# A graph layer on one core: GpSimd waits at every third batch, with a third buffer behind it

## The chip, the cores and the metric

One core of a Trainium2 chip runs the whole kernel. The metric is the device time of one execution in microseconds: 4755.34 us before, the median of three runs (4750.17 to 4755.39).

## What is computed

The graph has 12,500 nodes of 128 features and 412,500 edges, sorted by destination. Cut to what matters:

```python
theta = x[dst] - x[src]
w = sigmoid(relu(theta @ W1 + b1) @ W2 + b2)
agg = segment_sum(w * theta, dst)
indeg = segment_sum(ones, dst)
x = layernorm(x + agg + indeg * (x @ W4 + b4))
```

## The kernel before

A table in HBM holds a row of 256 floats for each node, `x @ W1` beside `x`; it is made first. The edges are then taken in 461 batches of seven tiles of 128 edges, four batches to a chunk that shares one window of 128 destination nodes. For each batch GpSimd gathers the source rows (seven indirect DMAs, a ring of six batches); TensorE makes the destination's side by a one-hot product from `parts` ("own side", `ps_z`), two batches deep in PSUM; VectorE subtracts, weighs by W2, reduces to the logit, builds the second one-hot and scales the rows; TensorE adds the batch up into `ps_sum` with two buffers of one-hot and scaled rows. 22 batches spread over the loop have their rows gathered early, ahead of the table ("held"). GpSimd waits before each batch for its ring slot, and for the own side of the batch three back; TensorE makes an own side one batch ahead of the sum.

Of the kernel before, what the change touches and what calls it, by code (L numbers as in the profile page):

```python
# [11 lines left out]
P = 128  # L12
F = 128
# [8 lines left out]
BT = 7  # L22
# [6 lines left out]
SW = F + 2  # L29


RB = 6
SLOTS = 4
DB = 2

# [2 lines left out]

HELD = 22
EARLY = 3
PACE = {10: 12, 13: 18, 16: 24}
PAIRS = (BT + 1) // 2
# [48 lines left out]
def wait(eng, sem, value):  # L93

    if value > 0:
        eng.wait_ge(sem, value)


def build(nc, x, src, dst, W1, b1, W2, b2, W4, b4, x_cols, x_turned, src_tiles, dst_tiles, firsts, out):
    z = Sizes(x.shape[0], src.shape[0])  # L100
    with ExitStack() as ctx:
# [48 lines left out]
        parts = sb("parts", [P, 2 * NB, F], BF16)  # L150
        away = sb("away", [P, 2, BATCH], BF16)
        hot_ne = sb("hot_ne", [P, 2, BATCH], BF16)
        hot_en = sb("hot_en", [P, 2, BT, P])
        diff = sb("diff", [P, BT, F])
        logit = sb("logit", [P, 2, BT])
        scaled_x = sb("scaled_x", [P, 2, BT, SW])

        window = sb("window", [P, 3, F])
        winT = sb("winT", [P, 2, P])
# [384 lines left out]
        def windows_gpsimd(pool):  # L544
            for h, g in enumerate(z.held):
                if h <= EARLY:
                    pool.wait_ge(src_in[h], 16 if h < EARLY else 16 * (EARLY + 1))
                    pool.sem_inc(pool_gate, 1)
                if h in PACE:
                    pool.wait_ge(turned, PACE[h])  # L550
                    pool.sem_inc(pool_gate, 1)
                for t in range(BT):
                    ids = bass.IndirectOffsetOnAxis(ap=src_at[:, g * BT + t:g * BT + t + 1], axis=0)
                    nc.gpsimd.indirect_dma_start(held_x[:, h * BT + t, :], None, x, ids).then_inc(held_in, 16)  # L554
            wait_for_table(pool)
            pool.wait_ge(judged, 1)
            pool.sem_inc(pool_gate, 1)
            for n, g in enumerate(ringed):
                if n >= RB:
                    pool.wait_ge(scaled, ringed[n - RB] + 1)  # L560
                    pool.sem_inc(pool_gate, 1)
                if n >= 3:
                    pool.wait_ge(z_ready, ringed[n - 3] + 1)
                    pool.sem_inc(pool_gate, 1)
                for t in range(tiles_of(g)):
                    ids = bass.IndirectOffsetOnAxis(ap=src_at[:, g * BT + t:g * BT + t + 1], axis=0)
                    nc.gpsimd.indirect_dma_start(gath[:, slot_of(g) + t, :], None, table, ids)\  # L567
                        .then_inc(gathered[place[g] % RB], 16)


        def windows_tensor(pe):
            def own_side(g):
                b, buf = g % 2, g % (2 * NB)
                wait(pe, relu_ready, g - 1)
                pe.wait_ge(parts_in[buf], 16 * (g // (2 * NB) + 1))
                pe.wait_ge(hot_ready, g + 1)
                for t in range(tiles_of(g)):
                    last = nc.tensor.matmul(ps_z[b][:, t, :], hot_ne[0:WK, b, t * P:(t + 1) * P],  # L578
                                            parts[0:WK, buf, :], start=True, stop=True)
                last.then_inc(z_ready, 1)  # L580

            def carry(c):

                pe.wait_ge(carry_ready, c)
                pe.wait_ge(sums_out, c)
                nc.tensor.matmul(ps_sum[:, 0:SW], carry_sel[:, c % 2, :], sums[:, :], start=True, stop=False)  # L586

            def add_up(g):
                b = g % 2
                stop = g + 1 == end_of(chunk_of(g))  # L590
                pe.wait_ge(hot_en_ready, g + 1)
                pe.wait_ge(scaled, g + 1)
                pe.wait_ge(wgt_col_ready, g + 1)
                for t in range(tiles_of(g)):
                    last = nc.tensor.matmul(ps_sum[:, 0:SW], hot_en[:, b, t, :], scaled_x[:, b, t, :],  # L595
                                            start=(g == 0 and t == 0), stop=(stop and t == tiles_of(g) - 1))
                last.then_inc(summed, 1)

            def project_window(c):
                pe.wait_ge(window_in[c % 3], 32 * (c // 3 + 1))  # L600
                wait(pe, win_read, c)
                nc.tensor.matmul(ps_win[:, 0:2 * F], winT[:, c % 2, :], w14[:, :], start=True, stop=True)\  # L602
                    .then_inc(win_ready, 1)

            pe.wait_ge(w_in, 16 * 2)
            for k in range(z.groups):
                project_group(pe, k)
                if k == z.groups // 2:
                    pe.wait_ge(col_placed, 1)
                    project_window(0)  # L610
            pe.wait_ge(turn_copied, z.groups)
            check_tensor(pe)
            own_side(0)
            for g in range(all_batches):
                c, j = chunk_and_place(g)
                if g + 1 < all_batches:
                    own_side(g + 1)
                if j == 0 and c < last_chunk:
                    pe.wait_ge(hot_en_ready, g + 1)
                    project_window(c + 1)  # L620
                if j == 0 and c:
                    carry(c)
                add_up(g)
                if held_step(g):
                    h, q, step_no = held_step(g)
                    if step_no == 0:
                        turn_held(pe, h, q)
                    if step_no == 2:
                        project_held(pe, h, q)


        def windows_scalar(act):
# [21 lines left out]

            def gate(g):
                b, n = g % 2, tiles_of(g)
                wait(act, summed, g - 1)
                act.wait_ge(logit_ready, g + 1)
                nc.scalar.activation(ps_wgt(g), logit[:, b, 0:n], ACT.Sigmoid, bias=b2_col[:, :])\  # L659
                    .then_inc(wgt_ready, 1)  # L660
                nc.scalar.activation(scaled_x[:, b, 0:n, F], logit[:, b, 0:n], ACT.Sigmoid, bias=b2_col[:, :])\  # L661
                    .then_inc(wgt_col_ready, 1)

            def high(c):
# [15 lines left out]
                    mid(0)  # L680
            act.wait_ge(const_in, 16 * 6)
            act.wait_ge(base_ready, 2)
            for g in range(2):
                distance(g)
                one_hot(g)
            load_dst_rows(2)
            for g in range(all_batches):
                c, j = chunk_and_place(g)
                if j == 2 and c < last_chunk:
                    mid(c + 1)  # L690
                gate(g)
                if j == 1 and c < last_chunk:
                    high(c + 1)
                if g + 2 < all_batches:
                    distance(g + 2)
                    one_hot(g + 2)
                if g % DB == DB - 1 and (g + 3) // DB * DB + DB < all_batches:
                    load_dst_rows((g + 3) // DB + 1)
                if held_step(g):
                    h, q, step_no = held_step(g)  # L700
                    if step_no == 1:
                        copy_heldT(act, h, q)
                    if step_no == 3:
                        copy_held(act, h, q)
# [15 lines left out]
        def windows_vector(dve):  # L720
# [25 lines left out]
                v.tensor_reduce(logit[:, b, 0:n], diff[:, 0:n, :], AX.X, ALU.add).then_inc(logit_ready, 1)  # L746

            def one_hot_rows(g):
                b, n, lo = g % 2, tiles_of(g), g * BT
                wait(dve, summed, g - 1)  # L750
                v.tensor_tensor(hot_en[:, b, 0:n, :],  # L751
                                ps_col.rearrange("p (a n) -> p a n", a=1).to_broadcast([P, n, P]),
                                rel[:, lo:lo + n].rearrange("p (t a) -> p t a", a=1).to_broadcast([P, n, P]),
                                ALU.is_equal).then_inc(hot_en_ready, 1)

            def scale_rows(g):
                b, n = g % 2, tiles_of(g)
                rows = held_x[:, held_no[g] * BT:held_no[g] * BT + n, :] if g in held_no else \
                    gath[:, slot_of(g):slot_of(g) + n, F:2 * F]
                dve.wait_ge(wgt_ready, g + 1)  # L760
                v.tensor_tensor(scaled_x[:, b, 0:n, 0:F], rows,  # L761
                                ps_wgt(g).rearrange("p (t a) -> p t a", a=1).to_broadcast([P, n, F]), ALU.mult)\
                    .then_inc(scaled, 1)

# [89 lines left out]
            for g in range(all_batches):  # L854
                c, j = chunk_and_place(g)
                difference(g)
                weigh(g)
                if j == 2 and c < last_chunk:
                    low(c + 1)
                add_logit(g)  # L860
                if j == 1 and c < last_chunk:
                    take_window(c + 1)
                one_hot_rows(g)
                if j == 0 and c:
                    take_sums(c - 1)
                scale_rows(g)
                if j == 1 and c < last_chunk:
                    take_high(c + 1)
                if j == 1 and c:
                    finish_rows(c - 1)  # L870
# [278 lines left out]
```

## Time and profile before

| What | Value |
|---|---|
| Time, median of three runs | 4755.34 us |
| Profiled execution | 4802.18 us, its span 4800.4 us |
| GpSimd (POOL) busy | 3054.6 us, 64% |
| VectorE (DVE) busy | 2931.3 us, 61% |
| TensorE matmuls (PE) busy | 1967.7 us, 41% |
| ScalarE (ACT) busy | 1241.4 us, 26% |
| DMA | 695.14 MB, mean 145 GB/s |
| Granted TensorE clock, mean | 0.631 of full speed |

A share of busy time is an average over the whole span. No engine is busy all the time, so what matters is the idle time of each, and what ended it. A release named "remote" is one that the profile can put down to no engine or queue it knows.

### The profile page before, as it was taken

To read this page: it belongs to the slowest core of one execution; us is meant where nothing else is said; L and a number is where in the kernel's file an instruction comes from. 1 tells how busy PE (TensorE), PEld (TensorE's weight loads), DVE (VectorE), ACT (ScalarE), POOL (GpSimd) and SP (SyncE) were. 2 spreads that over 40 slices of the span, in tenths; PEclk is the share of its full clock that TensorE was granted. 3 is DMA by queue.
4 is the path that set the end of the run, shared out by engine and by line. 5 is a ranking of instruction groups with operands and counts; after the bars stand their busy time and mean duration, and the time that the engine had idled before them with its cause. 6 is when DMAs were issued, how large, how long until landed. Compare 5 with 4: busy or idle time off the path is not lost.

```text
span 4800.4 us, 43092 instructions
## 1 busy us (share of the span) xinstructions
PE 1967.7 (41%) x10791; PEld 1814.8 (38%) x10791; DVE 2931.3 (61%) x4882; ACT 1241.4 (26%) x2277; POOL 3054.6 (64%) x3229
## 2 busy tenths in 40 slices
PE   2134444443434444444443444444434444444434
PEld 2133334433333334433343434334334344333333
DVE  2046566666656666666665666666666666666666
ACT  0122222222222222222222222222222222222222
POOL 6666666666666666666666666666666666666665
PEclk6556666656666666566666665666666666666665
DMA  5544545554544545444555555545554554455453
GB/s 174 144 130 145 144 144 145 147 144 145 146 144 146 152 137 152 145 146 146 145 146 143 147 145 151 146 143 144 147 146 145 145 145 146 145 147 149 142 149 103
DMA packets 347031, 695.14 MB, mean 145 GB/s; under 512 B 128517, under 2 KB 216875, under 8 KB 346527
## 3 DMA queue, kind: packets, MB, share of 16 engines
q0 software_dynamic: 152240, 412.56, 31.2%
q10 hardware_dynamic: 44965, 214.31, 13.5%
q1 hardware_dynamic: 149578, 65.51, 5.2%
q8 instruction: 89, 1.46, 0.1%
q14 instruction: 159, 1.30, 0.1%
HBM read 666.86 MB, written 31.64 MB: 146 GB/s over the span
## 4 chain that ended last, share of the span: by engine, by line
DVE 52%; another core or an unknown queue 28%; issue 15%; PE 4%; DVEq 1%; DMA 0%; ACT 0%; SPq 0%; ACTq 0%
DVE diff L738 10%; DVE ps_z L732 10%; DVE scaled_x L761 9%; DVE logit L746 8%; DVE hot_en L751 5%; PE ps_sum L595 2%; DVE square L714 2%; DVE rstd L716 1%; DVE mix L795 1%; DVE y L797 1%; PE ps_z L578 1%; DVE stats L800 1%; DVE own L772 1%; DVE sums L767 1%
## 5 line engine op out<-in xcount | busy, mean ns | idle before, releaser
L567 POOL DMA_INDIRECT arena<-table,src_at x3069 | 2903.6, 946 | 1646.5 <-issue 890.1
L595 PE MATMUL ps_sum<-scaled_x,hot_en 128*128 128x130 f32 x6446 | 1400.1, 401 | 1764.8 <-DVE scaled_x L761 1100.9
L595 PEld LDWEIGHTS ps_sum<-scaled_x,hot_en 128*128 128x128 f32 x6446 | 1309.7, 307 | 1837.6 <-issue 1837.6
L732 DVE TENSOR_TENSOR ps_z<-ps_z,arena 128x896 f32<-128x896 f32 x439 | 480.9, 1095 | 1400.9 <-remote 1212.1
L659 ACT ACTIVATE ps_log<-logit,b_col 128x7 f32<-128x7 f32 x461 | 124.5, 270 | 3191.7 <-DVE logit L746 2032.7
L746 DVE TENSOR_REDUCE logit<-diff 128x7 f32<-128x896 f32 x461 | 499.4, 1083 | 37.1 <-issue 1.4
L738 DVE SCALAR_TENSOR_TENSOR diff<-ps_z,w_rows 128x896 f32<-128x896 f32 x461 | 502.6, 1090 | 15.8
L751 DVE TENSOR_TENSOR hot_en<-ps_win,rel 128x896 f32<-128x896 f32 x461 | 497.9, 1080 | 0.0
L652 ACT ACTIVATE hot_ne<-away,ones_col 126x896 bf16<-126x896 bf16 x461 | 479.8, 1041 | 43.3 <-issue 1.1
L644 ACT ACTIVATE away<-dst_rows,neg_ids 126x896 bf16<-126x896 int32 x461 | 473.9, 1028 | 2.6 <-issue 2.6
L761 DVE TENSOR_TENSOR scaled_x<-arena,ps_log 128x896 f32<-128x896 f32 x439 | 473.3, 1078 | 0.0
L602 PE MATMUL ps_win<-w,winT 128*128 128x256 f32 x230 | 136.6, 696 | 792.0 <-DVE hot_en L751 500.6
L578 PE MATMUL ps_z<-parts,hot_ne 126*128 126x128 bf16 x3223 | 359.7, 267 | 114.8 <-issue 109.8
L602 PEld LDWEIGHTS ps_win<-w,winT 128*128 128x128 f32 x230 | 56.6, 305 | 820.3 <-DVE hot_en L751 517.4
L578 PEld LDWEIGHTS ps_z<-parts,hot_ne 126*128 126x128 bf16 x3223 | 307.9, 126 | 139.4 <-issue 119.9
L554 POOL DMA_INDIRECT held_x<-in_x,src_at x154 | 150.5, 977 | 70.3 <-issue 51.3
L661 ACT ACTIVATE scaled_x<-logit,b_col 128x7 f32<-128x7 f32 x461 | 134.2, 291 | 0.1
L732 DVE TENSOR_TENSOR ps_z<-ps_z,held_u 128x896 f32<-128x896 f32 x22 | 24.2, 1099 | 158.1 <-remote 151.7
L586 PEld LDWEIGHTS ps_sum<-sums,carry_sel 128*128 128x128 f32 x228 | 74.9, 330 | 30.1 <-issue 10.7
L714 DVE SCALAR_TENSOR_TENSOR square<-rstd,neg_half 128x1 f32<-128x1 f32 x345 | 78.1, 226 | 12.3
L451 PE MATMUL ps_hid<-w,held_xT 128*128 128x128 f32 x308 | 75.4, 383 | 7.2 <-issue 7.2
L586 PE MATMUL ps_sum<-sums,carry_sel 128*128 128x130 f32 x228 | 72.4, 421 | 9.2 <-DVE sums L767 8.2
(87 smaller groups left out, 931.6 us busy)
## 6 DMA issues: line engine op xcount, KB each, us to landing
dst_rows<-in_dst ACTq DMA_DIRECT2D x230, 882.0 KB
arena<-table,src_at POOLq DMA_INDIRECT x3069
parts<-parts_of SPq DMA_DIRECT2D x461, 31.5 KB
parts_of<-stage SPq DMA_DIRECT2D x115, 96.0 KB
winT<-in_x_cols SPq DMA_DIRECT2D x115, 64.0 KB
window<-in_x SPq DMA_DIRECT2D x115, 64.0 KB
out<-yout SPq DMA_DIRECT2D x115, 64.0 KB
arena<-in_x_turned SPq DMA_DIRECT2D x25, 250.0 KB
```

The costliest lines, as they stand in the source:

```text
L567: nc.gpsimd.indirect_dma_start(gath[:, slot_of(g) + t, :], None, table, ids)\
L578: last = nc.tensor.matmul(ps_z[b][:, t, :], hot_ne[0:WK, b, t * P:(t + 1) * P], parts[0:WK, buf, :], start=True, stop=True)
L595: last = nc.tensor.matmul(ps_sum[:, 0:SW], hot_en[:, b, t, :], scaled_x[:, b, t, :], start=(g == 0 and t == 0), stop=(stop and t == tiles_ ...
L602: nc.tensor.matmul(ps_win[:, 0:2 * F], winT[:, c % 2, :], w14[:, :], start=True, stop=True)\
L644: nc.scalar.activation(away[0:WK, b, 0:n], dst_rows[0:WK, p % 2, lo:lo + n], ACT.Abs, bias=neg_ids[0:WK, g:g + 1]).then_inc(away_ready, 1)
L652: nc.scalar.activation(hot_ne[0:WK, b, 0:n], away[0:WK, b, 0:n], ACT.Relu, bias=ones_col[0:WK, :], scale=-1.0).then_inc(hot_ready, 1)
L714: link(v.scalar_tensor_tensor(square[:, :], rstd[:, :], rstd[:, :], neg_half[:, :], ALU.mult, ALU.mult))
L732: v.tensor_tensor(ps_z[b][:, 0:n, :], ps_z[b][:, 0:n, :], u, ALU.subtract).then_inc(z_read, 1)
L738: v.scalar_tensor_tensor(diff[:, 0:n, :], ps_z[b][:, 0:n, :], 0.0, w2_rows[:, :].rearrange("p (a f) -> p a f", a=1).to_broadcast([P, n, F] ...
L746: v.tensor_reduce(logit[:, b, 0:n], diff[:, 0:n, :], AX.X, ALU.add).then_inc(logit_ready, 1)
L751: v.tensor_tensor(hot_en[:, b, 0:n, :], ps_col.rearrange("p (a n) -> p a n", a=1).to_broadcast([P, n, P]), rel[:, lo:lo + n].rearrange("p ...
L761: v.tensor_tensor(scaled_x[:, b, 0:n, 0:F], rows, ps_wgt(g).rearrange("p (t a) -> p t a", a=1).to_broadcast([P, n, F]), ALU.mult)\
```

## The change

GpSimd's wait for the own side three batches back is kept at every third batch only. TensorE makes the own side two batches ahead of the sum, and projects the window of a chunk two ahead at the last batch of a chunk. The one-hot `hot_en` and the scaled rows get three buffers each, and the waits for them look back one batch more. ScalarE makes its one-hot three batches ahead. On VectorE the sums of a chunk are taken in the second batch of the next chunk, and the steps of the next window each one batch earlier. 21 batches are gathered early, not 22.

```diff
+SB = 3
-HELD = 22
+HELD = 21
...
-        hot_en = sb("hot_en", [P, 2, BT, P])
+        hot_en = sb("hot_en", [P, SB, BT, P])
...
-        scaled_x = sb("scaled_x", [P, 2, BT, SW])
+        scaled_x = sb("scaled_x", [P, SB, BT, SW])
...
-                if n >= 3:
+                if n >= 3 and n % 3 == 0:
                     pool.wait_ge(z_ready, ringed[n - 3] + 1)
                     pool.sem_inc(pool_gate, 1)
...
             def add_up(g):
-                b = g % 2
+                b = g % SB
...
-            own_side(0)
+            for g in range(2):
+                own_side(g)
+            project_window(1)
             for g in range(all_batches):
                 c, j = chunk_and_place(g)
-                if g + 1 < all_batches:
-                    own_side(g + 1)
-                if j == 0 and c < last_chunk:
+                if g + 2 < all_batches:
+                    own_side(g + 2)
+                if j == NB - 1 and c + 2 <= last_chunk:
                     pe.wait_ge(hot_en_ready, g + 1)
-                    project_window(c + 1)
+                    project_window(c + 2)
                 if j == 0 and c:
                     carry(c)
                 add_up(g)
...
             def gate(g):
-                wait(act, summed, g - 1)
+                wait(act, summed, g + 1 - SB)
...
-            for g in range(2):
+            for g in range(3):
                 distance(g)
                 one_hot(g)
...
-                if j == 2 and c < last_chunk:
+                if j == 1 and c < last_chunk:
                     mid(c + 1)
                 gate(g)
-                if j == 1 and c < last_chunk:
+                if j == 0 and c < last_chunk:
                     high(c + 1)
-                if g + 2 < all_batches:
-                    distance(g + 2)
-                    one_hot(g + 2)
-                if g % DB == DB - 1 and (g + 3) // DB * DB + DB < all_batches:
-                    load_dst_rows((g + 3) // DB + 1)
+                if g + 3 < all_batches:
+                    distance(g + 3)
+                    one_hot(g + 3)
+                if g % DB == 0 and g + 3 + DB < all_batches:
+                    load_dst_rows((g + 2) // DB + 2)
...
             def one_hot_rows(g):
-                wait(dve, summed, g - 1)
+                wait(dve, summed, g + 1 - SB)
...
-                if j == 2 and c < last_chunk:
+                if j == 1 and c < last_chunk:
                     low(c + 1)
                 add_logit(g)
-                if j == 1 and c < last_chunk:
+                if j == 0 and c < last_chunk:
                     take_window(c + 1)
                 one_hot_rows(g)
-                if j == 0 and c:
+                if j == 1 and c:
                     take_sums(c - 1)
                 scale_rows(g)
-                if j == 1 and c < last_chunk:
+                if j == 0 and c < last_chunk:
                     take_high(c + 1)
```

## Rows read from the trace of the kernel before

**Rows 1.** One line's view of the gathers: count, duration, idle time by releaser.

```profile
L567 POOL DMA_INDIRECT arena<-table,src_at x3069: 940/946/1072, 222.2 to 4771.1; - x192
...
  remote: 602.4, 181
  PE ps_z L578: 150.1, 44
```

**Rows 2.** Timeline in mid loop: start, length, instruction, [idle before, releaser].

```profile
2414.80 1.10 DVE L732 TENSOR_TENSOR ps_z<-ps_z,arena 128x896 f32<-128x896 f32 x1 [7.63 <-remote]
2415.49 0.94 POOL L567 DMA_INDIRECT arena<-table,src_at  x1 [3.39 <-remote]
```

**Rows 3.** Timeline at the start of the loop, 222 to 300 us.

```profile
264.70 0.95 POOL L567 DMA_INDIRECT arena<-table,src_at  x1 [0.30 <-issue]
275.77 1.10 DVE L732 TENSOR_TENSOR ps_z<-ps_z,arena 128x896 f32<-128x896 f32 x1 [28.55 <-remote]
276.53 0.94 POOL L567 DMA_INDIRECT arena<-table,src_at  x1 [10.88 <-remote]
```

More of the change, by code:

```diff
@@ L660, in gate @@
                     .then_inc(wgt_ready, 1)
-                nc.scalar.activation(scaled_x[:, b, 0:n, F], logit[:, b, 0:n], ACT.Sigmoid, bias=b2_col[:, :])\
+                nc.scalar.activation(scaled_x[:, g % SB, 0:n, F], logit[:, b, 0:n], ACT.Sigmoid, bias=b2_col[:, :])\
                     .then_inc(wgt_col_ready, 1)
@@ L748, in one_hot_rows @@
             def one_hot_rows(g):
-                b, n, lo = g % 2, tiles_of(g), g * BT
-                wait(dve, summed, g - 1)
+                b, n, lo = g % SB, tiles_of(g), g * BT
+                wait(dve, summed, g + 1 - SB)
                 v.tensor_tensor(hot_en[:, b, 0:n, :],
@@ L760, in scale_rows @@
                 dve.wait_ge(wgt_ready, g + 1)
-                v.tensor_tensor(scaled_x[:, b, 0:n, 0:F], rows,
+                v.tensor_tensor(scaled_x[:, g % SB, 0:n, 0:F], rows,
                                 ps_wgt(g).rearrange("p (t a) -> p t a", a=1).to_broadcast([P, n, F]), ALU.mult)\
```

## The prediction

> In the loop GpSimd, which issues the indirect gathers, is the engine that runs out of time last. Its 3069 gathers begin between 222.2 and 4771.1 us, that is 4548.9 us; 225 pauses (181 put down to "remote", 44 to the own side's matmul) take 602.4 + 150.1 = 752.5 us, 3.34 us each, and the rest is 3796 us, 1.24 us a gather [rows 1]. A batch is seven gathers, so there is about one pause to every two batches. At the pause VectorE is idle too: it starts its subtraction at 2414.80 after 7.63 us, and GpSimd goes on at 2415.49, 0.69 us later [rows 2]. VectorE has slack: it idles because it waits with GpSimd.
>
> The change takes away two of three places where GpSimd can wait for the own side, and lets TensorE make that result earlier, right after the weighing of the batch two before. The third buffers and the later sums keep TensorE and VectorE from waiting for each other; I see no idle time there worth counting. If a pause costs what it costs now and comes once in three batches, 440 batches have 147 pauses, 147 x 3.34 = 491 us in place of 752.5. One early batch fewer adds 7 gathers, 9 us. Sum: 752.5 - 491 - 9 = 252 us less, 4755 - 252 = 4503 us.
>
> What I can't explain is what ends a pause: the own side awaited was recorded long before. If pauses are a hidden limit on gathers (4548.9 / 3069 = 1.48 us each [rows 1]), longer runs only give longer pauses, and the time is near 4765 us with the 7 added gathers.
>
> The strongest way to slower: at the start GpSimd issued five batches without a pause and then stood still 10.88 us while VectorE waited 28.55 us, 35 gathers in 276.53 - 222.2 = 54.3 us or 1.55 us each [rows 1, 3]; were running ahead to cost that throughout, 3076 x 1.55 = 4768 us of loop would give about 4975 us.
>
> I predict 4510 us, range 4380 to 4770; chances: faster by over 0.2% 0.78, within 0.2% 0.07, slower by over 0.2% 0.15.

## The result and the profile after

The changed kernel takes 5013.83 us, the kernel before 4755.12 us: a ratio of 1.0552, with an interval of 1.0539 to 1.0566. It is 259 us slower where 245 us faster was forecast. The profiled execution took 5012.8 us. That of the kernel before took 4802.18 us, 47 us above its median, so the two traces differ by 211 us and not by 259.

The page of the kernel after, its span and the groups that matter (line, engine, operation, busy time, mean, idle time before and its main releaser):

```profile
span 5011.0 us, 42740 instructions
...
L569 POOL DMA_INDIRECT arena<-table,src_at x3076 | 2912.0, 947 | 1857.3 <-issue 893.0
...
L736 DVE TENSOR_TENSOR ps_z<-ps_z,arena 128x896 f32<-128x896 f32 x440 | 482.4, 1096 | 715.0 <-remote 591.5
...
L588 PE MATMUL ps_sum<-sums,carry_sel 128*128 128x130 f32 x228 | 88.0, 489 | 1178.6 <-DVE sums L771 735.3
...
L776 DVE TENSOR_TENSOR own<-ps_win,b_rows 128x128 f32<-128x128 f32 x115 | 32.7, 285 | 455.0 <-remote 426.3
```

The gathers did not become slower (947 ns each, before 946), and the granted clock is nearly the same (0.626 of full speed, before 0.631); the time is in waits. GpSimd's, by the line's view of the gathers after, against [rows 1]:

```profile
L569 POOL DMA_INDIRECT arena<-table,src_at x3076: 940/946/1072, 210.3 to 4978.4; - x193
its engine sat idle before it (us, times) until:
  issue: 893.0, 2906
  PE ps_z L580: 706.5, 91
  remote: 249.5, 52
```

There are 143 pauses in place of 225, where the change leaves 146 waits, but they take 706.5 + 249.5 = 956.0 us in place of 752.5: 6.69 us each, not 3.34. The gathers now begin within 4978.4 - 210.3 = 4768.1 us, 219 us more than the 4548.9 us before: 203 us more pauses, 7 more gathers (9 us), and some 7 us of other spacing.

Mid loop, the timeline of the kernel after, against [rows 2]:

```profile
2418.70 0.95 POOL L569 DMA_INDIRECT arena<-table,src_at  x1 [0.30 <-issue]
2422.49 0.29 DVE L776 TENSOR_TENSOR own<-ps_win,b_rows 128x128 f32<-128x128 f32 x1 [13.15 <-remote]
...
2429.84 0.77 PE L588 MATMUL ps_sum<-sums,carry_sel 128*128 128x130 f32 x2 [12.29 <-DVE sums L771]
...
2433.44 0.95 PE L580 MATMUL ps_z<-parts,hot_ne 126*128 126x128 bf16 x7
...
2435.18 0.94 POOL L569 DMA_INDIRECT arena<-table,src_at  x1 [15.54 <-PE ps_z L580]
```

GpSimd ends its run of 21 gathers at 2419.65 and stands still for 15.54 us. VectorE has been idle for 13.15 us when it goes on at 2422.49, 2.84 us after GpSimd stopped. Only then do VectorE and TensorE work off the steps that lead to the own side GpSimd waits for, whose seven matmuls begin at 2433.44. In the kernel before, the pause ended 0.69 us after VectorE went on [rows 2]. The start of the loop is much as before [rows 3]: after 42 gathers without a pause GpSimd stood still for 12.67 us, until 275.20.

### The profile page after: what moved, and what is told of

The parts are those of the page before. It is cut to its first block, busy times and chain, and to the rows that moved or that the text cites. A ratio compares the mean times of both kernels' runs of the same rounds, so it can differ in the third digit from the quotient of the medians.

```text
span 5011.0 us, 42740 instructions
## 1 busy us (share of the span) xinstructions
PE 1916.9 (38%) x10770; PEld 1726.7 (34%) x10770; DVE 2933.2 (59%) x4882; ACT 1249.0 (25%) x2269; POOL 3057.2 (61%) x3229
## 4 chain that ended last, share of the span: by engine, by line
DVE 45%; another core or an unknown queue 33%; issue 16%; ACT 2%; PE 2%; ACTq 1%; DVEq 0%; DMA 0%; SPq 0%
DVE diff L742 9%; DVE scaled_x L765 8%; DVE ps_z L736 8%; DVE logit L750 7%; DVE hot_en L755 5%; DVE square L718 1%; ACTq L431 1%; DVE rstd L720 1%; PE ps_sum L597 1%; ACT away L648 1%; DVE y L801 1%; DVE mix L799 1%; DVE own L776 1%; DVE stats L804 1%
## 5 line engine op out<-in xcount | busy, mean ns | idle before, releaser
L597 PE MATMUL ps_sum<-scaled_x,hot_en 128*128 128x130 f32 x6446 | 1348.2, 377 | 826.5 <-issue 684.0
L597 PEld LDWEIGHTS ps_sum<-scaled_x,hot_en 128*128 128x128 f32 x6446 | 1269.2, 288 | 900.5 <-issue 882.0
L588 PE MATMUL ps_sum<-sums,carry_sel 128*128 128x130 f32 x228 | 88.0, 489 | 1178.6 <-DVE sums L771 735.3
L588 PEld LDWEIGHTS ps_sum<-sums,carry_sel 128*128 128x128 f32 x228 | 57.1, 311 | 1200.3 <-issue 1200.3
L580 PEld LDWEIGHTS ps_z<-parts,hot_ne 126*128 126x128 bf16 x3223 | 290.3, 122 | 521.1 <-issue 455.8
L776 DVE TENSOR_TENSOR own<-ps_win,b_rows 128x128 f32<-128x128 f32 x115 | 32.7, 285 | 455.0 <-remote 426.3
L671 ACT CAST stage<-own 128x128 bf16<-128x128 f32 x115 | 33.1, 287 | 403.8 <-DVE own L776 296.4
L771 DVE COPY sums<-ps_sum 128x130 f32<-128x130 f32 x115 | 32.7, 285 | 172.0 <-remote 168.0
```

## The experiments

Two theories. A: TensorE's semaphore updates come late while GpSimd issues gathers, so a run that goes on for three batches leaves VectorE and TensorE without work, and the own side awaited isn't there when GpSimd stops. B: the new order of work on TensorE and VectorE makes the own sides late. The first three runs separate the condition on the wait from the rest of the change; the last two ask what holds the updates.

### The new order, with the wait at every batch

```diff
-                if n >= 3 and n % 3 == 0:
+                if n >= 3:
```

> The changed kernel, but GpSimd waits for the own side three back at every batch again; order, buffers and early batches stay as changed. Theory A (long runs): semaphore updates of TensorE come late while GpSimd issues gathers without a stop, and only runs of 21 gathers are long enough that the awaited own side is not yet made when GpSimd stops. Then the runs are 14 again, pauses some 3.4 us each, and the time is 4735 to 4785 us. Theory B (order): the new order on TensorE (own side two ahead, sums taken in the second batch, so that the carry holds what is behind it) makes the own sides late, whatever GpSimd does. Then the time stays at 4950 us or above.

Measured: 4754.58 us, the kernel before 4754.31 us beside it, ratio 0.9999 (0.9989 to 1.001). All that the change costs goes away with this one condition, so the order, the third buffers, the later sums and the 21 early batches together cost nothing with the wait at every batch. One step of theory A missed: the runs did not go back to 14, and runs of 21 gathers are not harmful as such. By the trace's gaps, 84 of this kernel's 195 runs have 21 gathers, with pauses of 4.22 us after them, and the time is that of before. But here a run becomes so long only where the own sides it asks for on the way are already known; with the wait at every third batch it becomes so long in any case.

### The old order, with the wait at every third batch

```diff
-                if n >= 3:
+                if n >= 3 and n % 3 == 0:
```

> The kernel before, with the one condition on GpSimd's wait: every third batch only. Theory A (long runs): about 146 pauses of 6 to 7 us, many of them with an own side not yet made at the stop, and 4930 to 5030 us. Theory B (order): in the order of before a run of 21 gathers costs what such runs cost in the trace of before, 4.78 us; 146 x 4.78 = 698 us in place of 784 us for all pauses there, so some 85 us less, about 4670 us.

Measured: 5220.85 us against 4754.31 us, ratio 1.0976 (1.0957 to 1.0994). The condition alone costs 467 us, more than the whole change; the rest of the change gives 5221 - 5014 = 207 us back. Theory B falls: in the old order the loss is larger, not smaller. Theory A's size was too small. The line's view of the gathers in this kernel:

```profile
L567 POOL DMA_INDIRECT arena<-table,src_at x3069: 942/948/1066, 223.6 to 5184.3; - x192
its engine sat idle before it (us, times) until:
  PE ps_z L578: 999.8, 112
  issue: 892.8, 2912
  remote: 155.4, 32
```

144 pauses of (999.8 + 155.4) / 144 = 8.02 us. One of them, in its timeline:

```profile
2400.98 0.81 PE L578 MATMUL ps_z<-parts,hot_ne 126*128 126x128 bf16 x7
2405.61 3.37 PE L595 MATMUL ps_sum<-scaled_x,hot_en 128*128 128x130 f32 x14 [3.82 <-issue]
2408.77 0.95 PE L578 MATMUL ps_z<-parts,hot_ne 126*128 126x128 bf16 x7
...
2416.68 0.95 POOL L567 DMA_INDIRECT arena<-table,src_at  x1 [0.30 <-issue]
2421.18 1.10 DVE L732 TENSOR_TENSOR ps_z<-ps_z,held_u 128x896 f32<-128x896 f32 x1 [15.48 <-remote]
...
2429.51 0.56 PE L578 MATMUL ps_z<-parts,hot_ne 126*128 126x128 bf16 x7
2430.86 0.95 POOL L567 DMA_INDIRECT arena<-table,src_at  x1 [13.23 <-PE ps_z L578]
```

VectorE's batch at 2421.18 is an early one (`held_u`): it needs no gather of the loop, its early rows and its own side are enough, and the own side is recorded as ended at 2401.79. It starts 19 us later. The trace's semaphore records say why (time in us, the recorded end of the work or the update of its semaphore; `z_ready` is the own side, `summed` the batch's sum):

```
2401.79 end    z_ready   own side of the early batch
2408.98 end    summed    sum of the batch before it
2409.72 end    z_ready   next own side
2417.63        GpSimd's last gather of the run ends
2421.16 update z_ready
2421.30 update summed
2421.38 update z_ready
2430.07 end    z_ready   own side that GpSimd waits for
2430.08 update z_ready
```

Three updates of work whose ends are recorded across 7.9 us arrive within 0.22 us, 3.5 us after GpSimd stopped. The second and the third stand for 3.37 and 0.95 us of matmuls, more than 0.22 us, so most of that work was not still to be done. GpSimd then waits another 9.5 us for an own side two steps on; the update of that one comes 0.01 us after its end. Of this kernel's 145 pauses (by the gaps between gathers; the view has 144), 114 were of this kind (own side not made at the stop): 1009 us, 916 of them until it was made. The others took 4.87 us.

### The changed kernel, with the sums taken in the first batch

```diff
-                if j == 1 and c:
+                if j == 0 and c:
                     take_sums(c - 1)
```

> The changed kernel, but VectorE takes the sums of a chunk in the first batch of the next chunk again, as before; all else as changed. Theory B in its narrow form (the later sums hold TensorE at the carry, and the own sides behind it): most of the 259 us comes back, 4850 us or less. Theory A (long runs): the sums don't matter, 4980 to 5050 us.

Measured: 4957.22 us, ratio 1.0432 (1.04 to 1.0464). It lies between the two: the later sums cost 5014 - 4957 = 57 us of the 259. With the wait at every batch the new order as a whole, these sums in it, cost nothing. They are a part, not the main cause.

### Without the loads of destination rows

```diff
-                act.wait_ge(rows_of_dst_in[p % 2], 16 * (p // 2 + 1))
+                act.wait_ge(rows_of_dst_in[p % 2], 16)
...
-            load_dst_rows(2)
...
-                if g % DB == DB - 1 and (g + 3) // DB * DB + DB < all_batches:
-                    load_dst_rows((g + 3) // DB + 1)
```

> The kernel before without the repeated loads of destination rows on ScalarE's queue: only the first two of 231 are made, and all batches read these. It leaves out some 206 MB of DMA, and the own sides are wrong sums of the same size. The wait at every batch stays. If GpSimd's run of gathers is what holds TensorE's semaphore updates back: the updates still come in the pauses, runs of 14 still end in pauses of 3 to 3.6 us, and the time is 4690 to 4770 us. If the load of destination rows (882 KB, once in two batches, as often as the pauses) is what holds them: the pauses shrink to under 200 us in all, and the time falls to 4350 us or less.

Measured: 4784.32 us, the kernel before 4789.03 us beside it, ratio 0.9989 (0.9979 to 0.9998). DMA fell from 695.14 to 489.02 MB, and the pauses stayed at 592.9 + 124.1 = 717.0 us in 232. The loads are not what holds the updates. (These two kernels ran on another chip. The range was given as a time, and on this chip the kernel before lies above it; the ratio is what was expected.)

### Gathers of half the bytes

```diff
-                    nc.gpsimd.indirect_dma_start(gath[:, slot_of(g) + t, :], None, table, ids)\
+                    nc.gpsimd.indirect_dma_start(gath[:, slot_of(g) + t, 0:F], None, table, ids)\
...
-            gath[:, slot_of(g):slot_of(g) + n, F:2 * F]
+            gath[:, slot_of(g):slot_of(g) + n, 0:F]
```

> The kernel before with the same number of gathers, each of half the bytes: only the first 128 floats of a table row are gathered, and the rows that are scaled are these (the second half of the row is left out). If the issuing on GpSimd is what holds TensorE's updates back: runs and pauses as before, 4690 to 4770 us. If the bytes that the gathers move are: pauses of half the length or less, 750 us of pauses become 375 us or less, and the time is 4400 us or less.

Measured: 4785.36 us beside the same 4789.03 us, ratio 0.9985 (0.9976 to 0.9995). The lines of its page and of its view of the gathers:

```profile
q0 software_dynamic: 103136, 211.43, 17.8%
```

```profile
  remote: 548.4, 176
  PE ps_z L578: 174.5, 52
```

The gathers' queue moved 211.43 MB in place of 412.56, and the pauses stayed at 722.9 us in 228. The time lies above the range as in the run before, for the same reason. So the bytes of the gathers are not what holds TensorE's updates. The number of gathers was not varied, and which part of the issuing holds the updates, by which path inside the chip, no run here shows.

## Why the prediction was wrong

**The main cause** is the one condition that lets GpSimd stop at every third batch only. With that condition alone in the kernel before, the time rose from 4754 to 5221 us; with everything of the change but that condition, it was 4754.6 us, a ratio of 0.9999.

**The step that failed** is the price of a pause. The prediction reckoned that GpSimd would pause once in three batches, 147 times, at the 3.34 us that a pause took before, 491 us in all. The count was nearly right: the trace has 143. The pauses took 6.69 us each, 956.0 us, where the kernel before had 752.5 us in 225. A forecast of 261.5 us less from this term became 203.5 us more. Some of it was in the trace of before: there pauses after runs of 7, 14 and 21 gathers took 2.45, 3.40 and 4.78 us, though only 8 runs had 21. At 4.78 us, 147 pauses are 703 us, and the gain would have been some 40 us. The rest has to do with the reason for a pause.

**Why a pause grows.** The prediction took GpSimd's pauses as a loss that fewer waits would reduce, and could not say what ended one. TensorE's semaphore updates are what is late: while GpSimd issues a run of gathers they mostly don't come through, and a few us after it stops they come all together. In the kernel before with this condition alone, counted over its 145 runs, with own sides and sums together (some updates are missing from the trace: it has 852 for the 912 ends):

| | recorded ends | updates |
|---|---|---|
| first 10 us of a run | 306 | 133 |
| the rest of the run, to 1 us after the stop | 363 | 131 |
| later in the pause | 243 | 588 |

The lag goes with the gathers: of the ends recorded during a run 73 of 668 had their update within 0.05 us, of those recorded more than 4.2 us after the stop 211 of 211. VectorE's and ScalarE's updates show no such lag: those in the trace, about half, came 0.01 us after the end of the instruction in more than nine of ten. In that kernel every run but the first has 21 gathers whatever TensorE does, and yet the first update came 3.38 to 3.71 us after the stop in eight of ten pauses. It is not the data of the last gather that is waited for: the gathers' last packet ended 1.48 us after the stop, the update came after 3.58 us (medians). Gathers of half the bytes, and loads of destination rows left out, changed the time by less than 0.2% each. Whether only the update is held or also the result behind it, the trace does not show, nor by which path. A stop of GpSimd for another reason than this wait was not tried.

So a wait at every batch is more than a lost 3 us. GpSimd stops at the first batch whose update hasn't come, and stopping lets the update through. With the wait at every third batch it issues up to two batches more, in which VectorE has used up the own sides it knows of and stands idle (13.15 us at one stop of the changed kernel, 15.48 us at one of the kernel with the condition alone). When GpSimd then stops, the own side it needs is often not made at all. In the kernel before that was so in 18 of 224 pauses, in the changed kernel in 102 of 144, 7.46 us each; of their 761 us, 651 passed before it was made. In the other 42 it was there, and the pause took 4.84 us, close to the 4.78 us of such runs before.

The Trainium skill, "Perfetto Trace Analysis", section "Tensor Engine Instruction (MATMUL, LD_WEIGHTS)", states that a matmul's recorded end is estimated, and that its semaphore update is pushed once PSUM has acknowledged the bytes. The trace agrees that the two differ: in the kernel with the condition alone, an own side recorded as ended at 2401.79 us had its update at 2421.16 us.

**"VectorE has slack: it idles because it waits with GpSimd"** held only on average. VectorE was busy for 61% of the time, but it idles because the own side isn't known to it, for the same reason as GpSimd. Its slack could not be used by running GpSimd further ahead.

**The own side made two ahead, and the sums.** The prediction saw no idle time worth counting that the third buffers and the later sums would change. With the wait at every batch the new order changed nothing (0.9999). With the wait at every third batch it gave back 207 us of the 467 that the condition alone cost. The later sums within it cost 57 us: with the sums of a chunk taken in the first batch of the next again, the changed kernel took 4957 us.

**The way to slower** that the prediction gave a chance of 15% had the size: were running ahead to cost 1.55 us a gather throughout, as in the first five batches, the time would be 4975 us. It came to 4768.1 / 3076 = 1.55 us a gather and 5014 us. That the rates agree so closely is luck: the one came from a single pause of 10.88 us after 35 gathers, the other from 143 pauses of 6.69 us, most after 21. The other doubt, a hidden limit of 1.48 us a gather that would have kept the time near 4765 us, is not what the changed kernel showed, with 1.55 us.

## What to carry to other kernels

Before a wait is thinned out, find out what its end depends on: here the stop itself let the awaited updates through, so fewer stops made each twice as long (6.69 us, before 3.34). A wait that data doesn't need can still be a release. The pauses after runs of the new length that the trace already has are a better price than the mean pause, but a lower bound (4.78 us here): those runs became long because their own sides had come in time. Where an engine idles though the work it needs is recorded as done, look at the semaphore's update and not at the instruction's end.

## What the runs showed of the hardware

While GpSimd issues indirect gathers one behind the other (1.25 us apart), TensorE's semaphore updates mostly come late, by 19 us in the case shown, and VectorE's and ScalarE's don't (0.01 us). Without gathers TensorE's don't either (211 of 211 within 0.05 us). They come some 2.7 us after a run of mostly 14 gathers and 3.6 us after one of 21 (medians, kernel before and the condition alone). Half the bytes a gather, or 206 MB less of other DMA, changed the pauses little (723 and 717 us, before 752.5) and the time by less than 0.2% (0.9985 and 0.9989).

The Trainium skill, "Perfetto Trace Analysis", section "DMA Instruction — SWDGE (GPSIMD)", states that the recorded end of such a DMA is when the last descriptor is written, not when data has moved. The trace agrees: with half the bytes a gather still took 947 ns on GpSimd, before 946 ns.
